# A graph layer and a mixture of experts on one core: one-hot operations spread over the comparisons, statistics on another engine

## What was changed

Five things, all in the set-up before the first pass:

- The 150 one-hot operations no longer stand nine in a row. From pair 4 on, two of them (`HOT_STEP`) stand behind each comparison, up to pair 78. The degrees on TensorE follow group by group.
- x is loaded without other loads beside it on its queue: SP holds its fourth blanking until x has landed and then issues eleven loads of small inputs, which ACT's queue had issued. ScalarE takes the sum of each row of x (Copy with an accumulated output) and then the sum of squares of the deviation (Square); bn_stats and bn_aggr on VectorE go. VectorE waits for the sums at pair 12 (`P_MEAN`).
- `passed`, `low` and the normalised h come earlier (pair 14, chunk 8, block 66), and use bank 3 in place of bank 6. The keys have three banks in place of four.
- The first products come from block 84 on instead of 116. ScalarE copies them out unscaled, and scales the 25 tiles in place after block 170 when `dis` is there. TensorE waits for the table tile by tile in the first product of the pass.
- GpSimd loads the limits of chunk n + 1 behind the first half of chunk n, those of chunk 0 before it waits for the weights.

```diff
-KBANKS = 4
+KBANKS = 3
-DEG_STEP = 3
-DEG_ROUNDS = -(-len(DEG_COLS) // DEG_STEP)
+HOT_FIRST, HOT_STEP = 4, 2
+HOT_LAST = HOT_FIRST + (3 * len(DEG_COLS) - 1) // HOT_STEP
-LOW_CHUNK = DEG_ROUNDS + 5
-T_DEG, T_VAR, T_APPLY, T_TAB, TAB_STEP = (DEG_ROUNDS + 2) * CH, (DEG_ROUNDS + 6) * CH, (DEG_ROUNDS + 7) * CH, 116, 3
+LOW_CHUNK = 8
+P_MEAN, P_PASSED, P_SHIFT, P_DEG = 12, 14, 31, HOT_LAST + 4
+T_APPLY, T_TAB, TAB_STEP, T_DEG, T_SCALE = 66, 84, 3, 2 * P_DEG, 2 * P_DEG + 6
...
@@ SP
                 for t in range(VT):
                     if t >= 2:
                         sp.wait_ge(blanked[t % 2], 16 * (t // 2 + t % 2))
+                    if t == 3:
+                        sp.wait_ge(x_in, 32)
+                        for k, a in enumerate((g["gw1"], g["gw2"])):
+                            sp.dma_start(wmat[:, k, :, :], a.rearrange("(k p) d -> p k d", p=P)).then_inc(small_in, 16)
...
@@ GpSimd
                 for n in range(CHUNKS + 1):
                     if n < CHUNKS:
+                        if n == 0:
+                            load_needs(0)
                         pool.wait_ge(w_ready, n + 1)
-                        pool.reg_load(regs[0], even_need[0:1, n:n + 1])
-                        pool.reg_load(regs[1], odd_need[0:1, n:n + 1])
...
                         place(n, 0)
+                        if n + 1 < CHUNKS:
+                            load_needs(n + 1)
@@ VectorE
+                def pair(p):
+                    compare(p)
+                    j = (p - HOT_FIRST) * HOT_STEP
+                    for k in range(HOT_STEP):
+                        if 0 <= j + k < 3 * len(DEG_COLS):
+                            one_hot(j + k)
+                    if p == P_MEAN:
+                        dve.wait_ge(x_sum, NT)
+                        dve.tensor_scalar(x_off[:, :], x_tot[:, :], -1.0 / D, None, ALU.mult).then_inc(x_mean, 1)
+                    if p % 2 and p > 4:
+                        weigh(p // 2 - 1)
...
-                    for t in range((c - at_chunk) * 7, min(NT, (c - at_chunk + 1) * 7)) if c >= at_chunk else ():
-                        link(dve.bn_stats(stats[:, 0, :], xin[:, t, :]))
-                        ins = dve.bn_aggr(mv[:, t, :], stats[:, 0, :])
...
@@ ScalarE
+                act.wait_ge(x_in, 32)
+                for t in range(NT):
+                    act.activation(h[:, t, :], xin[:, t, :], ACT.Copy, accum_out=x_tot[:, t:t + 1]).then_inc(x_sum, 1)
+                act.wait_ge(x_mean, 1)
+                act.wait_ge(x_sum, NT)
+                for t in range(NT):
+                    act.activation(h[:, t, :], xin[:, t, :], ACT.Square, bias=x_off[:, t:t + 1], accum_out=x_tot[:, t:t + 1]).then_inc(x_dev, 1)
...
-                    act.activation(tab[q][:, t, :], bank(6, 0, D), ACT.Copy,
-                                   scale=dis[:, t:t + 1]).then_inc(tab_ready[q], 1)
+                    if q == 0:
+                        act.activation(tab[0][:, t, :], bank(3, 0, D), ACT.Copy).then_inc(prod_read, 1)
...
+                    if s == T_SCALE:
+                        act.wait_ge(dis_ready, 1)
+                        act.wait_ge(prod_read, NT)
+                        for t in range(NT):
+                            act.activation(tab[0][:, t, :], tab[0][:, t, :], ACT.Copy, scale=dis[:, t:t + 1]).then_inc(tab_ready[0], 1)
@@ TensorE
+                    if s % 2:
+                        for i in range(len(DEG_COLS)):
+                            if hot_pair(i) == s // 2 - 1:
+                                degrees(i)
...
-                pe.wait_ge(tab_ready[0], NT)
                 for k in range(2 * VT):
...
                     for s in range(NT):
+                        if k == 0:
+                            pe.wait_ge(tab_ready[0], s + 1)
```

More of the change, by code:

```diff
@@ L415, in _, with load_needs @@
                           allow_small_or_imprecise_dtypes=True).then_inc(late_consts, 1)
[L417 removed]
+                regs = [pool.alloc_register(f"blank_need{k}") for k in range(4)]
+                def load_needs(n):
+                    pool.reg_load(regs[2 * (n % 2)], even_need[0:1, n:n + 1])
+                    pool.reg_load(regs[2 * (n % 2) + 1], odd_need[0:1, n:n + 1])
                 def place(n, half):
@@ new lines, in pair @@
+                def pair(p):
[9 more added lines that the diff above has]
+                        weigh(p // 2 - 1)
+                    for k in range(2):
+                        if 0 <= 2 * p + k - T_APPLY - 1 < PAIRS:
+                            guard_h(2 * p + k - T_APPLY - 1)
@@ L618, in _ @@
+                pair(0)
+                pair(1)
                 link(dve.tensor_copy(work_i[:, :], dst_c))
@@ L622, in _ @@
                 link(dve.scalar_tensor_tensor(dst_lo, dst_hi, -float(P), dst_c, ALU.mult, ALU.add))
-                chunk(1)
-                at_chunk = 2 + DEG_ROUNDS
-                for c in range(2, CHUNKS):
-                    chunk(c)
-                    for i in range((c - 2) * DEG_STEP, min(len(DEG_COLS), (c - 1) * DEG_STEP)):
-                        one_hot(i)
-                    if c == at_chunk - 1:
+                for p in range(2, PAIRED):
+                    pair(p)
+                    if p == P_PASSED:
+                        for k in range(SC):
+                            ins = dve.tensor_scalar(passed[:, k, :], low[:, 0:NT * P], end_dst[:, k, 1:2], None, ALU.is_gt)
+                        ins.then_inc(passed_ready, 1)
+                    if p % 2 and 0 <= p // 2 - LOW_CHUNK < LOWS:
+                        k = p // 2 - LOW_CHUNK
+                        a = k * BANK
+                        w = min(BANK, NT * P - a)
+                        dve.wait_ge(low_ps, k + 1)
+                        dve.tensor_tensor(low[:, a:a + w], low[:, a:a + w], bank(3, 0, w), ALU.add).then_inc(low_ready, 1)
+                        if k == LOWS - 1:
+                            link(dve.memset(low[:, NT * P:NT * P + 1], 1e6))
+                    if p == P_SHIFT:
+                        dve.wait_ge(std_ready, 1)
+                        link(dve.reciprocal(rstd[:, :], rstd[:, :]))
+                        dve.tensor_tensor(shift0[:, :], x_off[:, :], rstd[:, :], ALU.mult).then_inc(shift_ready, 1)
+                    if p == P_DEG:
                         dve.wait_ge(hot_used, len(DEG_COLS))
@@ L1006, in _ @@
                             for c in range(SC):
-                                mm = pe.matmul(bank(6, 0, w), ones[:, :], passed[:, c, k * BANK:k * BANK + w], start=(c == 0), stop=(c == SC - 1))
+                                mm = pe.matmul(bank(3, 0, w), ones[:, :], passed[:, c, k * BANK:k * BANK + w], start=(c == 0), stop=(c == SC - 1))
                             mm.then_inc(low_ps, 1)
```

125 lines of the change are left out of this document (50 added, 75 removed).

## What the kernel has to compute

```python
row, col = edge_index[0], edge_index[1]          # src, dst; the edges come sorted by dst
ew  = jnp.clip(jnp.abs(_safe(edge_weight)), 1e-06, None)
deg = jax.ops.segment_sum(ew, col, num_segments=N) + 1.0
dis = jax.lax.rsqrt(deg)
for W, b, g, be in ((W1, b1, g1, be1), (W2, b2, g2, be2)):
    xw  = h @ W
    agg = jax.ops.segment_sum((dis[row] * ew * dis[col])[:, None] * xw[row], col, num_segments=N)
    agg = agg + (dis * dis)[:, None] * xw
    h   = _safe(relu(_layernorm(agg + b, g, be)) + h)
x = x + h                       # h began as _layernorm(x)
x = x + ffn(_layernorm(x))      # top 2 of 16 experts, then a layer norm
```

## Where the time went without the edit

| | us |
|---|---|
| median of 3 runs (1297.24 to 1298.89) | 1297.34 |
| the profiled execution's own time | 1299.26 |
| its span | 1297.5 |
| busy: PE, DVE, POOL, ACT | 1110.8, 776.2, 638.4, 281.1 |
| set-up, until the first pass starts | 0 to 248.8 |
| first pass | 248.8 to 630.9 |
| second pass, until about | 984 |
| experts and output | to the end |

### Profiler output for the unedited kernel

The page is one execution under the profiler, slowest core; times in us unless marked ns, Lnnn a source line. Parts: engine busy times, 40 slices in busy tenths (PEclk is TensorE's granted clock), DMA queues, the critical chain, the costliest instruction groups (busy, mean ns, idle before and its releaser), DMA issues. The chain is left out here.

```text
span 1297.5 us, 19246 instructions
## 1 busy us (share of the span) xinstructions
PE 1110.8 (86%) x6434; PEld 952.6 (73%) x6436; DVE 776.2 (60%) x2155; ACT 281.1 (22%) x613; POOL 638.4 (49%) x628
## 2 busy tenths in 40 slices
PE   1888239999999996878899999999994299999967
PEld 1667117888888885757778888888883299999964
DVE  8999979713443432223426888888877345554536
ACT  0000063301111111111211111111111033333337
POOL 3788777777777777773000111111111255555525
PEclk9999999999999998788979999999997599999989
DMA  9998004043333313132035544444535622222236
GB/s 352 407 400 336 1 1 153 8 153 122 133 110 123 111 64 102 52 102 102 0 118 185 204 141 170 153 174 148 179 123 170 210 67 74 72 74 70 72 103 231
DMA packets 76191, 180.75 MB, mean 139 GB/s; under 512 B 28914, under 2 KB 58236, under 8 KB 66364
## 3 DMA queue, kind: packets, MB, share of 16 engines
q1 hardware_dynamic: 43016, 150.21, 32.0%
q0 software_dynamic: 19776, 15.76, 4.6%
q10 hardware_dynamic: 13300, 13.53, 3.3%
HBM read 122.12 MB, written 57.33 MB: 138 GB/s over the span
## 5 line engine op out<-in xcount | busy, mean ns | idle before, releaser
L425 POOL DMA_INDIRECT weights_by_cell<-w_cell,cell x391 | 442.7, 1132 | 142.5 <-issue 116.1
L1087 PE MATMUL ps<-x_rows,w 128*128 128x256 f32 x1300 | 304.2, 389 | 29.7 <-DMA w<-weights_by_cell 29.4
L1087 PE MATMUL ps<-w 128*128 128x256 f32 x1300 | 303.4, 385 | 1.1 <-ACT w L815 1.1
L1087 PEld LDWEIGHTS ps<-x_rows,w 128*128 128x128 f32 x1300 | 251.9, 196 | 66.3 <-DMA w<-weights_by_cell 31.8
L1087 PEld LDWEIGHTS ps<-w 128*128 128x128 f32 x1300 | 243.4, 192 | 32.6 <-ACT w L815 2.6
L477 POOL DMA_INDIRECT token_and_home_of_slot<-pair,slot_id x50 | 49.6, 991 | 357.3 <-DVE slot_id L746 349.4
L1400 DVE TENSOR_SCALAR hidt<-ps,b1t 128x128 f32<-128x128 f32 x232 | 65.3, 344 | 96.0 <-PE ps L1261 96.0
L575 DVE TENSOR_TENSOR layer<-ps,w 128x1024 bf16<-128x1024 f32 x98 | 116.0, 1218 | 1.2 <-PE ps L929 0.7
L1273 PE MATMUL ps<-w,hidt 128*128 (+1 forms) x464 | 109.8, 380 | 0.0
L1261 PEld LDWEIGHTS ps<-xt,w1s 128*128 128x128 f32 x880 | 107.0, 192 | 2.8
L1261 PE MATMUL ps<-xt,w1s 128*128 128x128 f32 x880 | 107.1, 275 | 0.0
(11 more groups left out here) (233 smaller groups left out, 1294.9 us busy)
## 6 DMA issues: line engine op xcount, KB each, us to landing
w<-weights_by_cell SPq DMA_DIRECT2D x49, 1600.0 KB, 7.2
weights_by_cell<-w SPq DMA_DIRECT2D x26, 1600.0 KB, 9.6
w<-in_L_ffn_w_dram SPq DMA_DIRECT2D x32, 512.0 KB, 8.8
weights_by_cell<-w_cell,cell POOLq DMA_INDIRECT x391
w<-in_x_dram ACTq DMA_DIRECT2D x1, 3072.0 KB
hot<-in_x_dram ACTq DMA_DIRECT2D x24, 128.0 KB, 2.1
normalised_rows<-hot ACTq DMA_DIRECT2D x24, 128.0 KB, 4.9
out_dram<-w SPq DMA_DIRECT2D x24, 128.0 KB
```

Source lines behind the costliest of these rows:

```text
L425: pool.indirect_dma_start(adj[:, :], bass.IndirectOffsetOnAxis(ap=cell[0:m, c:c + 1].bitcast(U32), axis=0), w_cell[0:m, n, half * CH + j:h ...
L1087: mm = pe.matmul(bank(k % 2, 0, D), ring[:, place_of(k), s * P:(s + 1) * P], tab[q][:, s, :], start=(s == 0), stop=(s == NT - 1))
```

## On the chip

The kernel now needs 1.7% less time.

The changed kernel takes 1277.08 us (median of 4 runs, 1271.97 to 1277.26), the kernel before beside it 1297.63. The ratio is 0.983, with a 95% interval of 0.9805 to 0.9856: **faster by 20.5 us**. I had forecast 1257, so half of the 40 us that I expected is there. The profiled execution took 1277.26 us, with a span of 1275.5.

The account below looks back on a forecast made before the run. GpSimd's scatters were taken as the bound: 36.6 us from fewer held scatters plus 3.7 from limits loaded ahead, 40.3 off 1299.26, gave 1259.0, and 1257 as median. The range for 8 in 10 was 1245 to 1284.

Parts of the forecast that it names:

- Scatters bound the first pass: First pass over the weight matrix: GpSimd's 391 scatters set its end, as long as they come less than 46.3 us early.
- An earlier start of the pass is worth nothing: Set-up loop: the pass starts near 235 instead of 248.8, but scatters hold its end to 590.6; slack 20 us.
- Drifting starts lose 14 us in the one-hot stage: One-hots placed singly: scatter starts drift against the pairs, 0.135 us lost per scatter, 14 us in place of 51.6.
- free stretch: One-hot stage: the part of a pair in which scatters start unhurt, 1.05 us, 1.14 with the reduction.
- the lock: One-hot stage: starts tied to pairs, one scatter a pair, 51 us lost; fully locked had 6%, 1294.
- the other term: Scatters outside the one-hot stage: 3.5 and 9.5 us stay lost, plus 1 for two wide operations, 14 in all.
- Half locked: Rival, 12%: in the one-hot stage every second pair takes one scatter only, loss 32.5 us, time 1275.
- Limits ahead, 3.7 us: Start of GpSimd's scatters: register loads before the weights are ready let the first scatter start at 32.15, 3.7 us won.
- x and its statistics, no cost: Set-up: x loaded alone and its sums on ScalarE cost nothing while x is there by 60 us.
- The blanking DMAs do not hold the scatters: Set-up: one-hots cause the scatter delays; the rival that blanking DMAs cause them had 3%, 1294.
- its own sign of failure: One-hot stage: the forecast is wrong if most scatters take 1.4 to 1.9 us, that is, are locked.
- the step from one execution to the median: Final sum: the median of runs is 1.9 us below the profiled execution, taking 1259.0 to 1257.

Follow-up runs that it names:

- experiment four: The changed kernel plus about 20 us of idle VectorE work (39 reductions) in the last 13 pairs: 1272.38 us.
- experiment one: The changed kernel plus one unused 96-column VectorE reduction behind each comparison of the 75 pairs with one-hots: 1255.58 us.
- experiment eight: The changed kernel with the 96-column reduction behind each comparison, limits' registers loaded behind the wait for weights as in the kernel before: 1257.91 us.
- experiment seven: The changed kernel, the widest one-hot operation reading its table from PSUM instead of SBUF for the first 24 of 50: 1276.0 us.
- experiment six: The changed kernel with the widest one-hot written as eight 128-column tensor_scalar comparisons, one SBUF input and a number per partition: 1338.78 us.
- experiment nine: The changed kernel with three one-hots instead of two behind each comparison, and an unused 180-column reduction between comparison and one-hots: 1253.37 us.
- experiment three: The changed kernel with its one-hots in rounds of six behind every third pair: 1274.93 us.

## Review

### Why the prediction was right in kind and wrong in size

- **Scatters bound the first pass**: right. Last scatter, end of the pass and end of the span moved by 24.1, 24.3 and 22.0 us. In experiment four, 22 us of later start cost nothing, and in experiment one the pass ended 18.4 us earlier, though it started 9.4 us later (239.9), with 18.9 us less lost by the scatters.
- **An earlier start of the pass is worth nothing**: right. It started 18 us earlier (230.5; forecast 235).
- **Drifting starts lose 14 us in the one-hot stage**: this is the step that failed. The working put the free stretch at 1.05 to 1.14 us against 1.14 from release to next start and took it that the lock would break at each odd pair. Where the starts do drift, the price was even too high: 6.5 us in 64 scatters, where 0.135 each would give 8.6. But they drift only from 66 to 154 us. In the other two stretches 39 of 40 are held and 27.3 us go. So the stage lost 33.9 us in place of 14. By luck the other term was too high: outside the stage the scatters lost 8.8 us, and the prediction had 14. In all it is 42.7 instead of 28: 14.7 us of the gap, where the failed step alone would have made 19.9.
- **Why it drifts there**: by the trace, VectorE waits in that stretch for `low` (7.4 us in 6 waits, by pair 29) and does the guards of h (to about 130 us), which makes the pairs unequal, up to 4.3 us long. From 129 us on they repeat as at the start, 1.95 us on average. The lock takes until 142 to form, a single pair of 2.48 us (at 144) opens it for five scatters, and at 154 it is back for good. No run took these waits away, so this is argued and not shown.
- **"Half locked", 12%, 1275**: this is nearest to what happened, in time too, but not in its form. It was not every second pair; it was all pairs in under half of the stage.
- **Limits ahead, 3.7 us**: the first scatter starts at 32.51, as worked out (32.15), but the cause was mis-assigned. The loads put back cost 0.9 us (experiment eight). The other 2.5 us of the old gap (33.42 to 35.88) come from elsewhere in the change. The earlier trace rows names a blanking as releaser, which I had set aside; that it was the one, now earlier as x loads alone, is not shown. And 1.6 us are given back at once: the one-hots now stand ahead of the second chunk's weights, and the fifth scatter waits for them:

```profile
39.04 0.97 POOL L450 DMA_INDIRECT weights_by_cell<-w_cell,cell  x1 [1.57 <-DVE w_cell L608]
```

- **x and its statistics, no cost**: right. x is in by 29.57, ScalarE ends the sums at 39.6, and VectorE takes them at 51.80 without a wait.

```profile
29.57 0.42 ACT L824 ACTIVATE w<-w 128x256 f32<-128x256 f32 x1 [6.32 <-DMA w<-in_x_dram]
...
51.80 0.17 DVE L649 TENSOR_SCALAR x_off<-x_tot 128x25 f32<-128x25 f32 x1
```

- **The blanking DMAs do not hold the scatters**: right. In experiment seven 15 of 15 starts go through in the same stage under a changed operand, beside the same DMAs. And from 154 to 207 us, when the DMA engines are busy for 0.02 of the time, 27 of 28 are held.
- The prediction named its own sign of failure: most scatters of the stage at 1.4 to 1.9 us. From 41 to 66 and from 154 us on that is what the trace shows.

Of the 20.1 us between forecast and result, 16.0 are there at the end of the first pass (606.6 against 590.6): the 14.7 of the losses and the 1.6 of the fifth scatter make up that much. Another 2.3 lie behind the pass. In the step from one execution to the median I took 1.9 off, as in the kernel before, and in the changed one it is 0.2: 1.7 more.

### What to carry to other kernels

Where two engines run in step, one released by the other, write down the two periods before you count overlaps: an average over random starts holds only as long as nothing ties them, and a release that comes just as the next hold begins ties them for good. If the spacing is short of the edge by a tenth of a microsecond, a useless operation of that length is the cheapest experiment, and here it won as much again as the change itself (21.5 us and 20.5). Spread the operations that hold, and let the period be a whole number of the other engine's. Reading PSUM freed the scatters too (experiment seven), but for a longer operation and, in the form tried, for no gain in time.

### What the runs showed of the hardware

- What holds a scatter issued by GpSimd (0.97 us alone). Held until the end of the operation, then 0.81 to 0.84 us more, in the changed kernel: tensor_tensor (41.59: 1.36 us), scalar_tensor_tensor (529.98: 1.18) and copy_predicated (115.43: 1.17) with their tensors in SBUF, and tensor_scalar from SBUF to SBUF (57.86: 2.21, under one of 3200 columns). In experiment six also tensor_scalar of 128 columns in bfloat16 (32 of 32), with the earlier release told there. Not held: tensor_tensor with one input in PSUM, 15 of 15 of one kind and in the changed kernel, from the second scatter on, every start under a comparison that comes over 0.02 us ahead of the next one-hot; and reductions, 30 of 30 in the kernel of experiment nine. The comparisons (1.21 us) are longer than any one-hot (0.68). For tensor_tensor neither length nor output decides, but where the inputs are.
- A scatter under way is not stopped by a one-hot, but until about 0.63 us of age it is by the bfloat16 tensor_scalar (experiment six). When a scatter and a one-hot start within 5 ns of each other, VectorE mostly goes first: in all traces here 71 such scatters are held (161.64 and 165.53 in the changed kernel) and 2 are free, in experiment three at 98.83 and in experiment seven at 106.95.
- Between two holding operations in a row the scatter does not get in: not in a row of nine one-hots (4.25 us), and not between eight small ones whose starts are 0.27 us apart.
